# A post-norm decoder layer on one core: head pairs of fp32r products in row halves, wide stack loads, a reordered head and close

## The chip, the cores and the metric

The kernel runs on one core of a Trainium2 chip, once per launch. Its engines work side by side, each through its own queue in order: TensorE (PE; PEld are its weight loads), VectorE (DVE), ScalarE (ACT), GpSimd (POOL) and SyncE (SP), which here issues DMAs. They are kept in step by semaphores that the code waits for and raises by hand. The metric is the device time of one execution in microseconds, the median of several runs.

## The reference

There are B = 4 sequences of S = 512 rows of E = 256, all float32. Cut to what is computed, with `ln` a layernorm over the last axis without weights:

```python
qh, kh, vh = x @ Wq, x @ Wk, x @ Wv                    # 16 heads of depth 16
dist = max(q_norm - 2 * qh @ kh.T + k_norm, 0)         # per head, 512 x 512
scores = exp(-gamma[h] / sqrt(16) * dist)              # no softmax
scores = where(triu(k=1), scores, 0)
x = ln(x + (scores @ vh) @ Wo)
c = ctx_1024                                           # (4, 512, 256)
x = ln(x + (x + tril(c @ c.T) @ x))
x = ln(x + fake_fp8(x) @ fake_fp8(weight).T + bias)
```

`fake_fp8(t)` scales the whole tensor by 448 over its largest absolute value, rounds to fp8 and scales back, so the last product needs the largest value over all four sequences.

## The kernel before

The work on the four sequences is pipelined by hand. Each engine has a function `period(n, ...)`; period n holds the scores of sequence n, the preparation of sequence n+1 (transposes of x and the projections) and the close of sequence n−1 (output projection, layernorm, product with the context's gram matrix, layernorm, transposes of the result `x2`). A head of the program prepares sequence 0, period 0 has no close, period 3 has no preparation, and after it the close of the last sequence stands alone. A tail then quantises x2, multiplies, takes the row statistics and stores. The order of work on each engine is the order in which the functions are written; nothing is reordered at run time.

**Stacks and distances.** A head's negative exponent is one matmul, k_stack times q_stack, since the norms of q and k stand in the stacks as further rows. float32 is held there as three bf16 pieces: six blocks of 16 rows for the products of pieces, six norm rows and rows of ones, 128 rows in all. The pieces of the projections are made by ScalarE (L679 to L687) and VectorE (L901, L906), stored to `piece_dram` (L263) and loaded back in another shape: six loads of 16 partitions for each of q and k and for each half of the heads.

```python
for r, i in enumerate(pieces):
    sp.dma_start(stack[r * D:(r + 1) * D, c * HC:(c + 1) * HC, :], src[i]).then_inc(stack_ld[c], 16)
```

The norms go the same way through `norm_dram` (L287 out, L295 back). All of these DMAs are issued by SP in order, and `distances(b, p)` waits at p = 0 and p = 4 for those of its half. It makes a pair of heads in three parts (L447 to L454): one head's blocks of 512, 384 and 128 columns into `s_ps[0]`, the other's into `s_ps[1]`, and both heads' 256 columns into `z_ps`. ScalarE takes the exponential of each part (L706, L708), VectorE clamps it (L920), GpSimd masks it (L1229, L1232), and `attend` multiplies by v (L469), four heads at a time.

**Around them.** `attend_context` is L498, `context_gram` L437 in plain f32, the projections L380 in fp32r with a high and a low part (three passes of 512 columns per half of the contraction), `project_out` L483, `x2_transposed` L508. The layernorms add on VectorE (L932), take bn_stats row by row (L937) and bn_aggr (L942), get the reciprocal root from GpSimd (`rstd`, L1247) and are written by VectorE (L976). GpSimd also adds the bias to x2 (`x2b`, L1251).

**Head and tail.** In the head VectorE makes the clamp bounds (L1071 to L1073) before it splits x and the weights (L888, L893). The largest value over partitions is GpSimd's `partition_all_reduce` (L1329). In the tail ScalarE scales the rows for the residual (L853), TensorE puts them into a bank by a product with the identity (L645), and the quantised product adds to it (L651); GpSimd subtracts for three sequences (L1334) and VectorE for the last (L1206).

## Time and profile before

| | us |
|---|---|
| median of 3 runs | 288.58 |
| lowest and highest run | 288.24, 290.68 |
| the profiled execution, its span | 289.5 |
| busy in the span: TensorE, VectorE, ScalarE, GpSimd | 209.2, 183.6, 151.0, 125.0 |
| DMA | 29.71 MB, 103 GB/s on average |

The span is the profiled execution's time from its first to its last recorded instruction; for that execution no other time is given, so it stands against the median of the runs directly. A busy share is an average over stages with different limits: the first window (to 47.6 us) is the head up to the first distances, then come periods 0 to 3 (to 86.8, 138.7, 188.1 and 228.2), the close of the last sequence (to 255.3, from the output projection to the scale of the quantisation) and the tail.

### The profile page before, as it was taken

What the parts mean: (1) busy time and instruction counts of PE and PEld (TensorE: products, weight loads), DVE (VectorE), ACT (ScalarE), POOL (GpSimd) and SP (SyncE); (2) the same over time, 40 slices, a digit from 0 to 9 for tenths busy, and PEclk for the clock granted to TensorE, in tenths of its full rate; (3) what the DMA queues carried; (4) which work ended last, traced back from release to release, by engine and by line L of the source; (5) the groups of instructions that cost most, each with busy time, mean ns of one, the idle gap of its engine ahead of it and who ended that gap; (6) DMA issues with size and microseconds to landing.
All of it is one profiled execution on the core that took longest, in us unless ns stands there. A gap on an engine that the chain in (4) does not pass through costs nothing.

```text
span 289.5 us, 4196 instructions
## 1 busy us (share of the span) xinstructions
PE 209.2 (72%) x1364; PEld 129.7 (45%) x1364; DVE 183.6 (63%) x347; ACT 151.0 (52%) x248; POOL 125.0 (43%) x191
## 2 busy tenths in 40 slices
PE   0249974839599969895899989699979854215670
PEld 0238551513238646542676654384644543104440
DVE  4964535872913857982277898349896166179962
ACT  1307644956909764882667688286564200072084
POOL 8900000860953245357243435736586412207341
PEclk9999998977969999999799999999999979556967
DMA  6700894949959700596992049799010000000044
GB/s 181 237 0 0 200 138 156 142 82 212 240 164 141 113 2 0 163 152 177 214 149 45 0 155 145 174 183 170 7 69 1 0 2 0 0 0 1 0 145 145
DMA packets 26993, 29.71 MB, mean 103 GB/s; under 512 B 2528, under 2 KB 24800, under 8 KB 26976
## 3 DMA queue, kind: packets, MB, share of 16 engines
q1 hardware_dynamic: 25888, 28.46, 47.8%
q10 hardware_dynamic: 1088, 1.05, 1.1%
q8 instruction: 8, 0.13, 0.2%
q14 instruction: 9, 0.07, 0.1%
HBM read 20.72 MB, written 8.78 MB: 102 GB/s over the span
## 4 chain that ended last, share of the span: by engine, by line
PE 40%; DVE 18%; DMA 18%; SPq 8%; issue 5%; ACT 4%; POOL 4%; POOLq 0%; ACTq 0%; DVEq 0%
PE o_ps L469 9%; DMA norm_dram<-n_piece 8%; PE m_ps L498 7%; SPq L277 7%; DMA k_stack<-norm_dram 6%; PE s_ps L453 6%; PE m_ps L483 4%; PE m_ps L380 3%; PE m_ps L406 3%; DVE e_sb L1064 3%; DMA piece_dram<-piece 2%; PE s_ps L380 2%; DVE e_sb L1062 2%; PE m_ps L437 2%; DVE x L976 1%
## 5 line engine op out<-in xcount | busy, mean ns | idle before, releaser
L1229 POOL TENSOR_SCALAR_AFFINE_SELECT e_sb<-e_sb 128x384 f32<-128x384 f32 x64 | 48.2, 753 | 84.3 <-DVE e_sb L920 84.3
L920 DVE TENSOR_SCALAR e_sb<-e_sb,clamp_hi,clamp_lo 128x1280 f32<-128x1280 f32 x64 | 60.8, 979 | 35.8 <-ACT e_sb L708 35.6
L706 ACT ACTIVATE e_sb<-s_ps 128x1024 f32<-128x1024 f32 x64 | 63.2, 1039 | 23.5 <-PE s_ps L453 17.2
L453 PE MATMUL s_ps<-q_stack,k_stack 128*128 128x512 bf16 (+2 forms) x192 | 38.6, 326 | 17.5 <-DMA k_stack<-norm_dram 16.1
L469 PE MATMUL o_ps<-e_sb,v_sb 128*32 128x128 f32 (+3 forms) x512 | 44.6, 482 | 3.8 <-ACT oT L714 2.5
L453 PEld LDWEIGHTS s_ps<-q_stack,k_stack 128*128 128x128 bf16 x192 | 17.0, 102 | 34.8 <-DMA k_stack<-norm_dram 13.4
L1232 POOL TENSOR_SCALAR_AFFINE_SELECT e_sb<-e_sb 128x128 f32<-128x128 f32 x64 | 28.2, 441 | 0.0
L469 PEld LDWEIGHTS o_ps<-e_sb,v_sb 128*32 128x32 f32 x512 | 15.5, 118 | 26.7 <-issue 19.2
L1247 POOL TENSOR_TENSOR rstd<-var_eps,neg_half 128x2 f32<-128x2 f32 x16 | 12.8, 969 | 33.6 <-DVE var_eps L946 26.5
L708 ACT ACTIVATE e_sb<-z_ps 128x512 f32<-128x512 f32 x32 | 19.8, 618 | 11.3 <-PE z_ps L453 11.3
L498 PE MATMUL m_ps<-x,gram 128*128 128x256 f32 x80 | 19.9, 408 | 6.0 <-DVE x L976 3.4
L498 PEld LDWEIGHTS m_ps<-x,gram 128*128 128x128 f32 x80 | 16.0, 204 | 9.4 <-issue 6.9
L437 PE MATMUL m_ps<-cT 128*128 128x512 f32 (+3 forms) x64 | 18.3, 440 | 0.0
L483 PE MATMUL m_ps<-wo_sb,oT 128*128 128x256 f32 x64 | 15.2, 383 | 0.8 <-ACT oT L714 0.8
L976 DVE TENSOR_SCALAR x<-y,mean_var,rstd 128x256 f32<-128x256 f32 x32 | 12.3, 444 | 5.0 <-POOL rstd L1247 4.3
L645 PE MATMUL s_ps<-x2b,ident 128*128 128x256 f32 x16 | 6.3, 484 | 11.1 <-ACT x2b L853 11.1
L437 PEld LDWEIGHTS m_ps<-cT 128*128 128x128 f32 x64 | 10.6, 190 | 7.6 <-issue 4.4
L741 ACT ACTIVATE x2T<-m_ps 128x512 f32 (+1 forms) x4 | 2.4, 598 | 21.3 <-PE m_ps L508 21.3
L483 PEld LDWEIGHTS m_ps<-wo_sb,oT 128*128 128x128 f32 x64 | 11.6, 190 | 2.5 <-issue 1.0
L937 DVE BATCH_NORM_STATS2 stats<-y 128x6 f32<-128x256 f32 x32 | 12.0, 419 | 0.9
L453 PE MATMUL z_ps<-q_stack,k_stack 128*128 128x256 bf16 x64 | 12.6, 279 | 0.0
L726 ACT ACTIVATE gram<-m_ps 128x512 f32<-128x512 f32 (+1 forms) x12 | 6.3, 526 | 11.7 <-PE m_ps L437 11.7
(153 smaller groups left out, 394.2 us busy)
## 6 DMA issues: line engine op xcount, KB each, us to landing
piece_dram<-piece SPq DMA_DIRECT2D x16, 384.0 KB, 2.6
q_stack<-piece_dram SPq DMA_DIRECT2D x48, 128.0 KB, 4.1
k_stack<-piece_dram SPq DMA_DIRECT2D x48, 128.0 KB, 6.4
x_in<-in_x SPq DMA_DIRECT2D x4, 512.0 KB, 7.2
c_in<-in_ctx SPq DMA_DIRECT2D x4, 512.0 KB, 8.4
x_res<-in_x SPq DMA_DIRECT2D x4, 512.0 KB, 7.6
out_x<-x2b SPq DMA_DIRECT2D x8, 256.0 KB, 2.1
norm_dram<-n_piece SPq DMA_DIRECT2D x16, 24.0 KB
```

Source lines behind the costliest of these rows:

```text
L277: sp.dma_start(stack[r * D:(r + 1) * D, c * HC:(c + 1) * HC, :], src[i]).then_inc(stack_ld[c], 16)
L437: last = mm(m_ps[i % 2][:, at:at + w], cT[:, k, j * P:(j + 1) * P], cT[:, k, j * P:S], start=(k == 0), stop=(k == C - 1))
L453: last = mm(dst, k_stack[:, n, j * P:(j + 1) * P], q_stack[:, n, 0:w], start=True, stop=True)
L469: last = mm(o_ps[32 * q:32 * q + 32, 0:w], v_sb[:, j, head(GROUP * g + q), :], e_sb[:, slot, KEY_AT[j]:KEY_AT[j] + w], start=(g % 2 == 0 a ...
L483: last = mm(m_ps[p][:, (t % 2) * E:(t % 2 + 1) * E], oT[:, c, t * P:(t + 1) * P], wo_sb[:, c, :], start=(c == 0), stop=(c == C - 1))
L498: last = mm(m_ps[p][:, (t % 2) * E:(t % 2 + 1) * E], gram[:, at:at + P], x1[:, j, :], start=(j == 0), stop=(j == t))
L706: act_fn(e_sb[:, slot + i, 0:2 * S], s_ps[i][:], ACT.Exp).then_inc(exp_done, 1)
L708: act_fn(e_sb[:, slot:slot + 2, 2 * S:PACK], z_ps[:].rearrange("p (h s) -> p h s", h=2), ACT.Exp).then_inc(exp_done, 1)
L920: nc.vector.tensor_scalar(e, e, clamp_hi[:, head(h):head(h) + 1], clamp_lo[:, head(h):head(h) + 1], ALU.min, ALU.max).then_inc(clamped, 1)
L976: nc.vector.tensor_scalar(dst[:, t, :], y[:, t, :], mean_var[:, t, 0:1], rstd[:, t:t + 1], ALU.subtract, ALU.mult).then_inc(normed, 1)
L1229: g.affine_select(out=blocks, in_=blocks, compare_op=ALU.is_gt, fill=0.0, base=0, pattern=[[0, 3], [-1, P]], channel_multiplier=1)
L1232: g.affine_select(out=block0, in_=block0, compare_op=ALU.is_gt, fill=0.0, base=0, pattern=[[-1, P]], channel_multiplier=1).then_inc(masked, 1)
```

## The change

The stacks become fp32r with two pieces instead of three bf16 ones: three blocks of 16 rows and four norm rows, 52 rows. Two heads of a pair stand in the two row halves of the stacks (partitions 0 to 51 and 64 to 115), and their products alternate between the halves. The high piece is stored twice by one broadcast DMA and the rest once, so that a load takes 48 partitions at a time. Each distance pair keeps its 2560 columns, in another order: two blocks of 512, one of 256, two of 384, two of 128, one of 256. x is loaded once, into the buffer that also serves as residual.

In the order of the work: x comes first in SP's queue, the weights of q and k go through ScalarE's queue, the clamp bounds are made later, and 26 and 4 transposes of the identity (`warmed`) run ahead of the first projection. The last attend of a sequence moves behind the first distances of the next one; the x2 transposes move to the end of the period, ahead of the gram; `attend_context` is split. In the close more such transposes (`idled`) stand in TensorE's queue, the product with the gram goes in two halves, and the largest value is found by VectorE, a transpose and a product with a row of ones, in place of GpSimd's. bn_stats is fed two rows interleaved, and bn_aggr is dropped. In the tail the residual is put into the banks by a scaled identity, eight matmuls of 512 columns ahead of the quantised ones, and the subtraction is done by GpSimd for even sequences and by VectorE for odd ones. A power on constants is run by GpSimd in the head.

SP's queue in a steady period, before (a stack load has 16 partitions, 8 heads and 512 columns; norm rows come behind the loads of the first half):

```order
L263 DMA piece_dram<-piece 128x1536 x2
L277 DMA q_stack<-piece_dram 16x8x512 x6
L277 DMA k_stack<-piece_dram 16x8x512 x6
L300 DMA x_res<-in_x 128x4x256
L304 DMA x_in<-in_x 128x4x256
L287 DMA norm_dram<-n_piece 8x1536 x4
L295 DMA q_stack<-norm_dram 3x8x512
L295 DMA k_stack<-norm_dram 3x8x512
```

And after, from the second half's stores on:

```order
L283 DMA piece_dram<-piece 128x2x512
L289 DMA piece_dram<-piece 128x512
L314 DMA norm_dram<-n_piece 8x1024 x4
L324 DMA k_stack<-norm_dram 2x4x512 x2
L324 DMA q_stack<-norm_dram 2x4x512 x2
L305 DMA k_stack<-piece_dram 48x2048 x2
L305 DMA q_stack<-piece_dram 48x2048 x2
```

Twelve narrow loads became four wide ones per half, the norm rows stand ahead of the second half's loads, and the loads of x are gone from here.

TensorE at the end of the last period with scores, before (L437 is the gram, L469 an attend, L483 the output projection):

```order
L437 MATMUL m_ps<-cT 128x512 x2
L437 MATMUL m_ps<-cT 128x384 x2
L437 MATMUL m_ps<-cT 128x128 x2
L437 MATMUL m_ps<-cT 128x256 x2
L469 MATMUL o_ps<-e_sb,v_sb 32x512 x4
L469 MATMUL o_ps<-e_sb,v_sb 32x384 x4
L469 MATMUL o_ps<-e_sb,v_sb 32x256 x4
L469 MATMUL o_ps<-e_sb,v_sb 32x128 x4
L483 MATMUL m_ps<-wo_sb,oT 128x256 x8
```

After, at the seam of two periods (L600 are the x2 transposes, L491 the gram, L498 the first distances of the next sequence, L541 the attend):

```order
L600 MATMUL m_ps<-ident,x 128x128 x8
L491 MATMUL m_ps<-cT 128x512 x2
L491 MATMUL m_ps<-cT 128x384 x2
L491 MATMUL m_ps<-cT 128x128 x2
L491 MATMUL m_ps<-cT 128x256 x2
L498 MATMUL s_ps<-q_stack,k_stack 128x512 x2
L498 MATMUL z_ps<-q_stack,k_stack 128x256
L498 MATMUL s_ps<-q_stack,k_stack 128x384 x2
L498 MATMUL s_ps<-q_stack,k_stack 128x128 x2
L498 MATMUL z_ps<-q_stack,k_stack 128x256
L541 MATMUL o_ps<-e_sb,v_sb 32x512 x4
```

The x2 transposes come in ahead of the gram, and the attend now follows the next sequence's distances.

TensorE in the close, before (L498 the product with the gram, L508 the x2 transposes, L645 and L651 the tail):

```order
L483 MATMUL m_ps<-wo_sb,oT 128x256 x8
L498 MATMUL m_ps<-x,gram 128x256 x10
L508 MATMUL m_ps<-ident,x 128x128 x8
L645 MATMUL s_ps<-x2b,ident 128x256
L651 MATMUL s_ps<-wqT,e_sb 128x256 x2
```

And after (L605 are the idle transposes, L567 and L574 the halves of the product, L731 and L733 the largest value):

```order
L555 MATMUL m_ps<-wo_sb,oT 128x256 x8
L605 MATMUL s_ps<-ident 128x128 x14
L567 MATMUL m_ps<-x,gram 128x256 x3
L567 MATMUL z_ps<-x,gram 128x256 x2
L567 MATMUL o_ps<-x,gram 128x256 x2
L574 MATMUL z_ps<-x,gram 128x256
L574 MATMUL o_ps<-x,gram 128x256 x2
L605 MATMUL s_ps<-ident 128x128 x22
L600 MATMUL m_ps<-ident,x 128x128 x8
L605 MATMUL s_ps<-ident 128x128 x4
L731 MATMUL o_ps<-ident,fin 1x128
L733 MATMUL z_ps<-square 128x1
```

Forty transposes of nothing new came in, and the product is in two groups, the first of which needs only half of the normalised rows.

The core of the diff:

```diff
-Q_PIECE = (0, 0, 0, 1, 1, 2)
-K_PIECE = (0, 1, 2, 0, 1, 0)
+TOP_AT = (slice(0, 2), slice(0, 3, 2))
+REST_AT = (slice(2, 3), slice(1, 2))
...
-            def store(pb, u):
-                sp.dma_start(piece_dram[cell_of(pb, u)].rearrange("a p i s -> p (a i) s"), piece[:, u]).then_inc(piece_st[u], 16)
+            def top_out(pb, u):
+                sp.wait_ge(piece1, 4 * pb + u + 1)
+                sp.dma_start(piece_dram[cell_of(pb, u)].rearrange("a i p s -> p (a i) s")[:, TOP_AT[u % 2], :],
+                             piece[:, u, 0:1, :].bitcast(F32).to_broadcast([P, 2, S])).then_inc(piece_st[u], 16)
+            def rest_out(pb, u):
+                sp.wait_ge(rest_dve, 4 * pb + u + 1)
+                sp.dma_start(piece_dram[cell_of(pb, u)].rearrange("a i p s -> p (a i) s")[:, REST_AT[u % 2], :],
+                             piece[:, u, 1:2, :].bitcast(F32)).then_inc(piece_st[u], 16)
...
-                for r, i in enumerate(pieces):
-                    sp.dma_start(stack[r * D:(r + 1) * D, c * HC:(c + 1) * HC, :], src[i]).then_inc(stack_ld[c], 16)
+                for z in range(2):
+                    sp.dma_start(stack[HALF * z:HALF * z + NORM, c * QUAD + heads.start:c * QUAD + heads.stop, :].bitcast(F32),
+                                 src[z][:, heads, :]).then_inc(landed or stack_ld[c], 16)
...
+            def product(dst, p, h, j):
+                w, n = P * (j + 1), stacked(2 * p + h)
+                rows = slice(HALF * h, HALF * h + ROWS)
+                return mm(dst, k_stack[rows, n, j * P:(j + 1) * P], q_stack[rows, n, 0:w], start=True, stop=True)
...
-                    for h, j in ((i, 3), (i, 2), (i, 0)) if i < 2 else ((0, 1), (1, 1)):
-                        w, n = P * (j + 1), head(2 * p + h)
-                        dst = s_ps[h][:, KEY_AT[j]:KEY_AT[j] + w] if i < 2 else z_ps[:, h * w:(h + 1) * w]
-                        last = mm(dst, k_stack[:, n, j * P:(j + 1) * P], q_stack[:, n, 0:w], start=True, stop=True)
+                for h in range(2):
+                    product(s_ps[0][:, h * S:(h + 1) * S], p, h, 3).then_inc(a_mm, 1)
+                product(z_ps[:, 2 * P:4 * P], p, 1, 1).then_inc(z_half, 1)
+                for h in range(2):
+                    product(s_ps[1][:, h * S:h * S + 3 * P], p, h, 2)
+                for h in range(2):
+                    product(s_ps[1][:, h * S + 3 * P:(h + 1) * S], p, h, 0).then_inc(b_mm, 1)
+                product(z_ps[:, 0:2 * P], p, 0, 1).then_inc(z_mm, 1)
...
+            def idled(times):
+                for _ in range(times):
+                    tr(s_ps[1][:, 0:P], ident[:], ident[:])
...
+            warmed(26)
+            x_transposed(0, 0, False)
+            x_transposed(0, 1, False)
+            warmed(4)
+            project_first(first_bank[0])
...
-                for t in range(2):
-                    last = nc.vector.bn_stats(stats[:, 2 * p + t, :], rows[:, t, :])
+                rows = y[:, 2 * p:2 * p + 2, :].rearrange("p t e -> p e t")
+                nc.vector.bn_stats(stats[:, p, :], rows).then_inc(seen, 1)
...
-            g.partition_all_reduce(fin[:, 6:10], amax[:, 0:B], P, bass.bass_isa.ReduceOp.max).then_inc(amax_all, 1)
+            tr(banks[5][0:1, 0:P], fin[:, 0:1], ident[:]).then_inc(amax_row, 1)
+            mm(banks[4][:, 0:1], ones_row, top, start=True, stop=True).then_inc(amax_spread, 1)
...
-                    mm(banks[n][:, t * E:(t + 1) * E], ident[:], x2b[:, 2 * n + t, :], start=True, stop=False)
+                mm(banks[n][:, :], ident_s, x2b[:, 2 * n:2 * n + 2, :], start=True, stop=False)
```

## Rows read from the trace of the kernel before

**Rows 1.** Page part 4: shares of the chain that ended last, by engine.

```profile
PE 40%; DVE 18%; DMA 18%; SPq 8%; issue 5%; ACT 4%; POOL 4%; POOLq 0%; ACTq 0%; DVEq 0%
```

**Rows 2.** Windows by stage: from:to, us; PE, PEld, DVE, ACT, POOL busy; granted clock; DMA share.

```profile
0.00:47.60 47.60, 24.17 (x112) 17.89 (x112) 28.33 (x40) 19.00 (x39) 14.26 (x15) 1.00 0.52 124
47.60:86.80 39.20, 30.66 (x212) 12.74 (x212) 22.12 (x25) 24.08 (x34) 22.65 (x36) 0.78 0.82 173
86.80:138.70 51.90, 44.37 (x328) 27.99 (x325) 34.19 (x63) 33.50 (x56) 23.07 (x41) 1.00 0.61 113
138.70:188.10 49.40, 45.92 (x325) 29.20 (x326) 34.29 (x63) 33.10 (x55) 23.27 (x41) 0.97 0.64 120
188.10:228.20 40.10, 36.64 (x285) 22.41 (x285) 27.42 (x51) 24.44 (x39) 23.38 (x41) 1.00 0.41 78
228.20:255.30 27.10, 11.85 (x44) 9.31 (x44) 11.72 (x38) 0.60 (x1) 6.17 (x7) 0.76 0.00 1
255.30:289.50 34.20, 15.56 (x64) 10.18 (x64) 25.56 (x68) 16.25 (x24) 12.19 (x11) 0.70 0.17 62
```

**Rows 3.** Timeline of the head: start, us, engine, operation, [idle before <-releaser].

```profile
4.22 3.53 DVE L1071 TENSOR_SCALAR clamp_lo<-fin 128x16 f32<-128x16 f32 x1
...
18.57 0.79 PE L380 MATMUL s_ps<-xT_high,wq_high 128*128 128x512 f32 x1 [8.93 <-DVE wk_low L893]
```

**Rows 4.** Timeline, PE at the start of periods 2 and 3.

```profile
138.70 0.55 PE L453 MATMUL s_ps<-q_stack,k_stack 128*128 128x512 bf16 x2 [3.98 <-DMA k_stack<-norm_dram]
...
188.07 0.55 PE L453 MATMUL s_ps<-q_stack,k_stack 128*128 128x512 bf16 x2 [2.29 <-DMA k_stack<-norm_dram]
```

**Rows 5.** Chain that ended last, in order of time: start, us, what.

```profile
18.57 6.89 PE s_ps L380 x18
...
37.85 7.34 DMA norm_dram<-n_piece
...
54.37 7.96 DMA k_stack<-norm_dram
...
101.28 2.79 PE m_ps L380 x12
...
107.45 4.59 PE m_ps L498 x20
...
136.38 2.10 DMA k_stack<-norm_dram
...
220.58 4.51 PE m_ps L437 x16
...
235.26 6.26 PE m_ps L498 x20
...
245.71 2.36 POOL x2b L1251
248.31 5.75 issue
...
276.09 1.04 ACT x2b L853
...
278.83 0.85 PE m_ps L645 x2
```

**Rows 6.** Groups by line and form: busy, mean ns of one, idle before, releaser.

```profile
L706 ACT ACTIVATE e_sb<-s_ps 128x1024 f32<-128x1024 f32 x64 | 63.2, 1039 | 23.5 <-PE s_ps L453 17.2 <-PE o_ps L469 6.3
...
L708 ACT ACTIVATE e_sb<-z_ps 128x512 f32<-128x512 f32 x32 | 19.8, 618 | 11.3 <-PE z_ps L453 11.3
...
L1247 POOL TENSOR_TENSOR rstd<-var_eps,neg_half 128x2 f32<-128x2 f32 x16 | 12.8, 969 | 33.6 <-DVE var_eps L946 26.5 <-issue 7.1
```

**Rows 7.** Windows of 1.4 and 2 us, columns as in group 2, then GB/s.

```profile
29.80:31.20 1.40, 0.83 (x7) 0.49 (x5) 0.14 (x1) 1.40 (x6) 0.00 (x0) 1.00 1.02 408
36.00:38.00 2.00, 1.44 (x10) 1.02 (x9) 0.76 (x2) 0.97 (x2) 0.00 (x0) 1.00 1.13 140
236.00:238.00 2.00, 2.00 (x6) 1.62 (x5) 0.17 (x2) 0.00 (x0) 0.00 (x0) 0.50 0.03 8
```

1031 lines of the change are left out of this document (518 added, 513 removed).

## The prediction

> **What bounds the kernel now.** I read the chain that ended last first: TensorE holds 40% of it, DMA and SP's queue 26% together, VectorE 18%, and "issue", time in which nothing visible holds the engine, 5% [rows 1]. So no engine bounds the whole; the stages do, one by one. The windows by stage [rows 2] are the frame of the sum. In the head (0 to 47.6 us) TensorE is busy for half the time. In period 0 (to 86.8) the DMA share is 0.82 and the clock only 0.78. In periods 1 and 2 TensorE is busy for 44.37 of 51.90 and 45.92 of 49.40 us: there it is the bound, and waits are what can be had beside fewer columns. Period 3 is the same with less in it. The close (228.2 to 255.3) has no exponentials and leaves every engine idle more than half the time, at a clock of 0.76; that is latency, one step after the other. The tail is VectorE (25.56 of 34.20) with TensorE behind it at 0.70.
>
> The single waits come from the timeline and the chain. The head: VectorE spends 3.53 us on a 128x16 operation, the first of three alike, and TensorE's first projection waits 8.93 us for VectorE, until 18.57 [rows 3]. Then a small norm transfer takes 7.34 us, and one back 7.96, where the same one takes 2.10 when nothing is ahead of it [rows 5]. TensorE stands idle for the norm rows of the next batch at the start of period 2 for 3.98 us and of period 3 for 2.29 [rows 4]. In the close there is one hole of 5.75 us of "issue" before GpSimd's reduction over the partitions, right behind a bias add of 2.36 us on the same engine [rows 5].
>
> **The change, stage by stage.** Each term is against the profiled execution's span of 289.5 us.
>
> Head. Three things move. (a) The three clamp operations leave the front of VectorE's queue, x is SP's first transfer, and the projection weights go through ScalarE's queue: the first projection starts when x is transposed and split. TensorE had waited 8.93 us on VectorE alone [rows 3], so without that wait it starts at 9.64; x first in the queue instead of second gives another 0.6: near 9.0 instead of 18.57, −9.6. Two weight loads are now issued ahead of ScalarE's first pass, which waits for x anyway. (b) 26 and 4 filler transposes run ahead of it. The 18 projection matmuls took 6.89 us, 0.383 each, where 12 of the same size took 2.79, 0.2325 each, in a period at full clock [rows 5]; at that rate 4.2, −2.7. (c) From there to the first distances it took 22.1 us (25.46 to 47.6). What has to run now: four passes of about 0.65 each (piece, rest, norm piece, norm rest; a 128x512 pass of ScalarE is 0.618 [rows 6]), 2.6; stores of some 0.77 MB at the 408 GB/s that stores reach [rows 7], 1.9; the first heads' loads, 3 (768 KB per stack half at between the 140 GB/s of 16-partition loads and 408 [rows 7] is 1.9 to 5.5, and only the first heads are needed); one norm transfer that the loads don't hide, 2.1 [rows 5]; 0.2 of semaphores. That is 9.8, −12.3. Together −24.6: first distances at 23.0. Between the ends: 20, if the loads run at the stores' rate and the norms hide; 30, if the norm store still takes 7.34 and the loads 140 GB/s.
>
> Period 0. The stacks now come in 8 wide loads per batch instead of 24 narrow ones, and the norms of the second half aren't behind them. The floor is then ScalarE: 16 pieces of 1.039 and 8 of 0.618 are 21.6 [rows 6]; pieces and squares of batch 1 add 8 of 0.62, 5.0, evictions 1.9, and I keep 3.5 for the gaps, 32.0 against 39.20: −7.2. The second half's stacks should land 12 to 15 us after the first distances, and distances 4 come up after 4 x 2.7 = 11: about even. If they land late, up to +4; without the gaps −3.5.
>
> Periods 1 and 2. The idle 3.98 and 2.29 go [rows 4], −6.3: in the order the next batch's norms stand before two context transposes, an attend, eight x2 transposes and the gram's 4.51 us [rows 5], which is more than the two transfers of 2.10. The half 0 loads go out even before that. GpSimd's 7.1 us "issue" ahead of its first power [rows 6] goes to the head, where a power is now run on nothing: TensorE had other work then, so I take a third, −2.5 (bounds 0 and −3.5). Distances: a pair is 2560 columns; at 0.2325 per 512 this is 1.16 us in one pass after another, and 0.58 if the two row halves ran fully beside each other. No row of before shows two row halves, so I take 0.95, nearer to the serial row; −0.21 x 8 x 2 = −3.4 (bounds 0 and −9.3). New waits: the norms of the next batch stand behind distances 7 and wait for VectorE's last rest, with the attend and both transposes queued behind them; the x2 transposes wait for the last normalised rows, with the gram, the next period's distances and thus ScalarE behind them. Two passes of about 0.62 and their semaphores, 1.45 per period, +2.9 (bounds 0 and +10). The two-row statistics take two aggregates per pass away and leave the elements the same: nothing, since VectorE is busy for 34 of 50 us. The last attend of a batch now stands behind distances 0 of the next, where its 16 matmuls cover ScalarE's first exponentials; nothing, as long as TensorE bounds the stage. Together −9.3.
>
> Period 3. It has no preparation, so only the distances count: −0.21 x 8 = −1.7.
>
> Close. The reduction over partitions goes from GpSimd to two VectorE reductions, one transpose and one matmul: 5.75 of "issue" [rows 5] become about 2.0, −3.7. The bias add, 2.36 [rows 5], no longer stands before it in GpSimd's queue, −1.8 (some of it is under the largest value's own pass). Fillers ahead of the context product: 20 matmuls at 6.26 become 4.59, as in period 1 [rows 5], −1.7; the output projection's 16 gain about as much by the clock, −1.7. Its halves overlap with the layernorm's, and the aggregates leave the chain, −2.7. Together −11.6, 27.1 to 15.5. Bounds: −6 without the clock's two terms and half of the overlap, −14.
>
> Tail. The scaled copy of the residual on ScalarE, 1.04 for the last [rows 5], is gone, and identity times residual, 0.85 per batch for four [rows 5], runs ahead of the quantised rows as eight wide matmuls: −1.0 −3.4. The subtraction is shared between GpSimd and VectorE, which gives VectorE one pass more ahead of the third batch, +0.7. Together −3.7 (bounds 0 and −6).
>
> Sum: −24.6 −7.2 −9.3 −1.7 −11.6 −3.7 = −58.1, a span of 231.4. The median of the runs, 288.58, is 0.9 below the profiled span; I carry that over: **230.5 us**. A measurement of this kernel tells about 1% from no change.
>
> **Rivals.**
> (1) The transfers still hold TensorE. More bytes move than before (stacks stored twice and in fp32), and a transfer of some KB may still wait behind 768 KB ones: the row against the change is 7.34 and 7.96 us for such a one [rows 5]. For it: SP's queue stays in order. Against it: the norms are now ahead of the loads of their half. If the period starts wait 4 us each (three of them), and period 0 another 3 in the middle: +15, 245.5.
> (2) The fillers don't hold the clock. In the close TensorE was busy for all of a 2 us window and was granted 0.50, the 1.2 GHz level [rows 7], so the clock was at its lower level there with the engine at work. Then the close and the head lose the terms put down to the clock: 1.7 + 1.7 + 2.7, and some 1.5 of the tail: +7.6, and up to 2 of transposes on the path: 238. The Trainium skill, "TensorE: Matmul & The Clock Gate", Part 4 (PE-mode transpose), says that a transpose doesn't count as activity for the clock the way a matmul does; by that rule these fillers, all transposes, would do nothing, and the time would be this rival's. No row of before shows the clock after transposes alone.
> (3) The halves run fully beside each other: a pair takes 0.58, −0.37 x 32 = −11.8, of which ScalarE takes back a quarter: 221. The Trainium skill, "TensorEngine Tiling (Array Packing)", Theoretical Speedup, gives up to 2x for a contraction of at most 64; no row here shows it, and I have put my term between.
> (4) The slower side: products of 52 fp32r rows in a half go at the rate of plain f32. The gram's 16 f32 matmuls, also 2560 columns, take 4.51 [rows 5]: a pair would take 4.5 instead of 0.95, +114 over 32 pairs, of which TensorE's idle time swallows some 8: 336. It decides from +58.1/32 = 1.8 per pair on, a pair of 2.8. Against it: the projections are fp32r already, and go at 0.2325 per 512 columns.
>
> **How the numbers follow.** Forecast 0.50, rival 1 0.20, rival 2 0.13, rival 3 0.14, rival 4 0.03. The first four are all far below 288: faster by over 1% 0.96, the same 0.01 for a mixture nobody listed, slower 0.03. The forecast's own range, from the bounds of the head (−3, +7), period 0 (−3.5, +4) and the rest, is 222 to 240. The range 217 to 248 takes in rivals 1 to 3 with about 4 us of their own uncertainty, and leaves out rival 4 and the pile-up of the upper bounds.
>
> **What would show it.** In the changed profile: the first distances between 20 and 30 us; no wait over 1 us for norm_dram at a period's start; a pair's six s_ps and two z_ps matmuls in about 0.95; the granted clock at 1.00 from the close's context product on; the stretch from the last output projection to the quantised rows' scale near 15 us. I would be wrong above all if the head were not shortened by 20 (its stores and loads run beside three other large transfers), or if a steady period stayed at 50, which the new waits of TensorE would then have to show.

## The result and the profile after

The changed kernel takes 250.22 us (median of 4, 249.35 to 250.91) against 289.63 before in the same series: a ratio of 0.862, interval 0.856 to 0.868. Forecast were 230.5 and a range of 217 to 248: the sign and most of the mechanism held, the size did not, and the time lies above the range. A ratio and its interval compare the means of a kernel's executions without those that fell into a slower state, so it can differ from the quotient of the medians.

The page's part 4 of the changed kernel, the chain by engine. Against [rows 1] DMA and SP's queue fell from 26% to 11%, and TensorE rose from 40 to 56%:

```profile
PE 56%; DVE 15%; DMA 9%; issue 6%; ACT 6%; POOL 4%; SPq 2%; ACTq 1%; DVEq 0%; POOLq 0%
```

Its windows by the same stages, columns as in [rows 2] and GB/s last:

```profile
0.00:24.50 24.50, 18.58 (x106) 14.49 (x106) 15.78 (x26) 13.17 (x26) 7.24 (x12) 1.00 0.74 212
24.50:66.50 42.00, 32.13 (x216) 18.97 (x217) 21.46 (x31) 26.51 (x38) 17.65 (x36) 0.88 0.89 231
66.50:114.10 47.60, 45.26 (x326) 29.78 (x326) 30.55 (x46) 30.05 (x49) 18.77 (x36) 0.96 0.71 170
114.10:160.20 46.10, 43.79 (x327) 29.11 (x326) 31.16 (x46) 30.43 (x50) 22.16 (x41) 1.00 0.64 161
160.20:202.00 41.80, 38.35 (x318) 24.63 (x317) 26.39 (x39) 25.53 (x41) 26.45 (x46) 1.00 0.22 40
202.00:219.70 17.70, 14.93 (x94) 13.14 (x95) 12.05 (x31) 0.64 (x2) 6.06 (x6) 1.00 0.00 1
219.70:248.10 28.40, 13.12 (x51) 6.58 (x49) 22.68 (x45) 11.93 (x20) 10.30 (x10) 0.75 0.22 74
```

Each window beside its counterpart gives the balance: head 24.5 (before 47.6), period 0 42.0 (39.2), period 1 47.6 (51.9), period 2 46.1 (49.4), period 3 41.8 (40.1), close 17.7 (27.1), tail 28.4 (34.2). The last attend of a sequence, 2.3 us, now stands behind the next one's first distances; like for like, period 0 is 44.3 and period 3 is 39.5. So one stage got worse, the one in which the DMA share is 0.89 and TensorE is busy for 32 of 42 us. The timeline of TensorE there has two waits; the profile finds no releaser for the second (its "issue"):

```profile
44.40 0.80 PE L498 MATMUL s_ps<-q_stack,k_stack 52*128 52x512 f32 x2 [4.33 <-DMA q_stack<-norm_dram]
66.53 0.80 PE L498 MATMUL s_ps<-q_stack,k_stack 52*128 52x512 f32 x2 [4.48 <-issue]
```

These are the distances of sequence 0's second half and the first ones of sequence 1. Ahead of the second, SP's queue issues the norm loads of sequence 1 from 62.90 on, after waiting 9.4 us for their stores. The chain, in order of time, leads to them through SP's transfers:

```profile
10.30 3.05 PE s_ps L410 x12
...
16.32 4.95 DMA norm_dram<-n_piece
...
26.29 7.73 DMA piece_dram<-piece
...
35.77 8.59 DMA q_stack<-norm_dram
...
219.66 1.16 ACT e_sb L945
```

(219.66 is the end of the close, the first quantising pass.) A norm transfer of 16 KB takes 8.59 us; in SP's queue it stands right behind the stack loads of its half, issued up to 34.38. What stands around it is seen in windows of period 0:

```profile
28.00:32.00 4.00, 3.88 (x21) 2.40 (x19) 2.16 (x4) 3.52 (x6) 2.15 (x4) 0.88 1.07 394
36.00:40.00 4.00, 4.00 (x42) 2.48 (x34) 1.71 (x3) 2.27 (x4) 2.13 (x4) 1.00 1.07 186
50.00:54.00 4.00, 4.00 (x46) 2.16 (x45) 3.04 (x5) 3.10 (x5) 1.53 (x4) 1.00 1.04 168
58.00:60.00 2.00, 2.00 (x14) 1.33 (x16) 2.00 (x3) 1.73 (x4) 1.15 (x2) 1.00 1.06 404
```

All four have the DMA engines full (share over 1). In the first and the last the piece stores run, at some 400 GB/s; in the two between, the stack loads of 48 partitions, at 168 to 186, not far above the 140 of 16 partitions [rows 7]. The stacks of a half (of the heads) are 1.5 MB, some 8.6 us at such a rate. Period 0 moves 9.69 MB at 231 GB/s; before it was 6.77 MB.

The pair of distances, in period 2: the six s_ps and two z_ps products start at 118.97, and the next line at 119.95, so 0.98 us for a pair (forecast 0.95):

```profile
118.97 0.67 PE L498 MATMUL s_ps<-q_stack,k_stack 52*128 52x512 f32 x3
119.31 0.28 PE L498 MATMUL z_ps<-q_stack,k_stack 52*128 52x256 f32 x1
119.42 0.39 PE L498 MATMUL s_ps<-q_stack,k_stack 52*128 52x384 f32 x3
119.64 0.38 PE L498 MATMUL z_ps<-q_stack,k_stack 52*128 52x256 f32 x1
119.95 0.39 PE L456 MATMUL m_ps<-wv_high,xT_high 128*128 128x256 f32 x1
```

### The profile page after: what moved, and what is told of

It reads as the page before. It is cut to its first block, busy times and chain, and to the rows that moved or that the text cites. A ratio compares the mean times of both kernels' runs of the same rounds, so it can differ in the third digit from the quotient of the medians.

```text
span 248.1 us, 4081 instructions
## 1 busy us (share of the span) xinstructions
PE 206.2 (83%) x1429; PEld 136.7 (55%) x1429; DVE 160.1 (65%) x263; ACT 138.3 (56%) x225; POOL 108.6 (44%) x186
## 4 chain that ended last, share of the span: by engine, by line
PE 56%; DVE 15%; DMA 9%; issue 6%; ACT 6%; POOL 4%; SPq 2%; ACTq 1%; DVEq 0%; POOLq 0%
PE o_ps L541 12%; PE m_ps L491 7%; PE s_ps L498 7%; PE m_ps L555 6%; PE m_ps L456 4%; PE m_ps L590 4%; PE m_ps L410 4%; DMA q_stack<-norm_dram 3%; DMA piece_dram<-piece 3%; DVE x L1054 3%; DVE e_sb L1130 2%; POOL e_sb L1295 2%; DVE e_sb L1128 2%; ACT x2b L956 2%; DMA norm_dram<-n_piece 2%
## 5 line engine op out<-in xcount | busy, mean ns | idle before, releaser
L809 ACT ACTIVATE e_sb<-s_ps 128x1024 f32<-128x1024 f32 x32 | 33.1, 1034 | 24.8 <-PE s_ps L498 24.5
L541 PE MATMUL o_ps<-e_sb,v_sb 128*32 128x128 f32 (+3 forms) x512 | 39.3, 444 | 2.9 <-POOL e_sb L1298 2.9
L498 PE MATMUL s_ps<-q_stack,k_stack 52*128 52x512 f32 (+2 forms) x192 | 29.2, 368 | 12.2 <-DMA q_stack<-norm_dram 7.6
L498 PEld LDWEIGHTS s_ps<-q_stack,k_stack 52*128 52x128 f32 x192 | 20.4, 196 | 25.5 <-issue 15.4
L817 ACT ACTIVATE e_sb<-s_ps 128x1024 f32<-128x1024 f32 x32 | 33.6, 1050 | 0.0
L541 PEld LDWEIGHTS o_ps<-e_sb,v_sb 128*32 128x32 f32 x512 | 14.8, 111 | 24.7 <-issue 17.2
L1298 POOL TENSOR_SCALAR_AFFINE_SELECT e_sb<-e_sb 128x128 f32<-128x128 f32 x64 | 22.0, 344 | 0.0
L498 PE MATMUL z_ps<-q_stack,k_stack 52*128 52x256 f32 x64 | 21.6, 337 | 0.0
L491 PE MATMUL m_ps<-cT 128*128 128x512 f32 (+3 forms) x64 | 18.5, 440 | 0.9 <-ACT x2T L850 0.9
L1313 POOL TENSOR_TENSOR rstd<-var_eps,neg_half 128x2 f32<-128x2 f32 x16 | 12.6, 792 | 12.0 <-DVE var_eps L1033 12.0
L590 PE MATMUL m_ps<-x,gram 128*128 128x256 f32 x60 | 14.7, 386 | 0.0
L491 PEld LDWEIGHTS m_ps<-cT 128*128 128x128 f32 x64 | 10.5, 190 | 7.5 <-issue 4.9
L555 PEld LDWEIGHTS m_ps<-wo_sb,oT 128*128 128x128 f32 x64 | 11.6, 190 | 2.7 <-issue 1.0
L498 PEld LDWEIGHTS z_ps<-q_stack,k_stack 52*128 52x128 f32 x64 | 12.6, 197 | 0.8
L1054 DVE TENSOR_SCALAR x<-y,stats,rstd 128x256 f32<-128x256 f32 x32 | 12.3, 438 | 0.5 <-POOL rstd L1313 0.3
L1019 DVE TENSOR_TENSOR y<-m_ps,x2b 128x512 f32<-128x512 f32 x8 | 5.5, 692 | 10.3 <-PE m_ps L555 10.2
```

The costliest lines, as they stand in the source:

```text
L491: last = mm(m_ps[i % 2][:, at:at + w], cT[:, k, j * P:(j + 1) * P], cT[:, k, j * P:S], start=(k == 0), stop=(k == C - 1))
L498: return mm(dst, k_stack[rows, n, j * P:(j + 1) * P], q_stack[rows, n, 0:w], start=True, stop=True)
L541: last = mm(o_ps[32 * q:32 * q + 32, 0:w], v_sb[:, j, head(n), :], e_sb[:, slot, KEY_AT[j]:KEY_AT[j] + w], start=(g % 2 == 0 and j == 3), ...
L555: last = mm(m_ps[p][:, (t % 2) * E:(t % 2 + 1) * E], oT[:, c, t * P:(t + 1) * P], wo_sb[:, c, :], start=(c == 0), stop=(c == C - 1))
L590: last = mm(m_ps[0][:, (t % 2) * E:(t % 2 + 1) * E], gram[:, at:at + P], x1[:, j, :], start=(j == 0), stop=(j == t))
L809: act_fn(e_sb[:, slot:slot + 2, 0:S], s_ps[0][:].rearrange("p (h s) -> p h s", h=2), ACT.Exp).then_inc(exp_done, 1)
```

## The experiments

The medians of the kernel before differ by up to a per cent between the series, so a run is compared with those of its own series where it can be; the first and the third have no unedited run of the changed kernel. Theories at the start: period 0 is long because small transfers stand behind large ones in **SP's order**, or because the **transfers' own time** (bytes over rate; the expectations call this the volume theory) fills it.

**First series** (before: 291.43 us).

Norms of period 0 through ScalarE's queue:

```diff
-            norms_out(0, 1)                 # SP
+            norms_out(0, 1)                 # ScalarE, after x_transposed(1, 1)
-            norms_back(0, 1)                # SP, behind load(0, 3)
+            norms_back(0, 1)                # ScalarE, after pieces(1, 0)
...
+            norms_out(1, 0); norms_out(1, 1)  # ScalarE, after exps(0, 5)
+            norms_back(1, 0)                  # ScalarE, ahead of exps(0, 7)
```

> Only the queue of the small norm transfers in period 0 is changed (sequence 0's second half, out and back, and sequence 1 out with its first half back): ScalarE issues them instead of SyncE. Order theory: period 0 is 42.0 us because these transfers of some KB stand behind 1.5 MB of stack loads (8.6 us) and 1.5 MB of stores (3.9 us) in SyncE's queue. Then TensorE's wait of 4.48 us ahead of the first distances of sequence 1 goes, the wait of 4.33 ahead of the second half's distances shrinks by about 2 (the norms landed 2.3 behind the loads), and the time is 243 to 246. Volume theory: the DMA engines are full (0.89) and whichever queue is used the small transfers share them with the same bytes; the time is 249 to 251.

Measured: 250.72 us, ratio 0.8655 (0.857 to 0.874): no gain that can be told. Both waits did shrink, the first to 1.35 and the one ahead of sequence 1 to 0.94: in this kernel's timeline TensorE starts there at 61.93 and then stands for masks, since ScalarE's exponentials were behind its own wait for the norm store, which the chain shows at 7.62 us:

```profile
61.93 0.49 PE L502 MATMUL s_ps<-q_stack,k_stack 52*128 52x512 f32 x2 [0.94 <-DMA q_stack<-norm_dram]
65.43 1.08 PE L545 MATMUL o_ps<-e_sb,v_sb 128*32 128x512 f32 x4 [2.45 <-POOL e_sb L1334]
```

And the line of its chain on the norm store, start and duration:

```profile
50.85 7.62 DMA norm_dram<-n_piece
```

Of the 4.6 us by which sequence 1 starts earlier, 0.9 are left at the next transposes of x (80.27 for 81.18), and they go in a wait of 1.00 for norm rows at the start of period 2 (114.24).

Order in SP's queue is thus not all that makes a small transfer slow: on a queue of its own it still takes 7.62 us while the engines are full (DMA share 1.00 in this stretch). The Trainium skill, DMA: Bandwidth & Descriptors, section Queues, rings and completion order, says that a transfer's completion is reported only once the earlier writes of its engines are through, whatever their queue. The 7.62 us agrees with that, but plain sharing of full engines could give it too, and no run here separates the two.

Context and Wo later:

```diff
-            sp.dma_start(c_in[:], ...)      # ahead of top_out(0, 2)
-            sp.dma_start(wo_sb[:], ...)
...
             norms_back(0, 1)
+            sp.dma_start(c_in[:], ...)
+            sp.dma_start(wo_sb[:], ...)
```

> The loads of the context (512 KB) and of Wo (256 KB) are issued behind the second half's stacks and norms of sequence 0 instead of ahead of its stores. Order theory: what stands in front in the queue delays the first wait of period 0 (4.33 us), 768 KB at 200 to 400 GB/s is 2 to 4 us; some of it comes back in the second wait, which has the same bytes ahead of it: 247.5 to 249. Volume theory: the bytes have to pass before the second wait in either place, 249.5 to 250.5. If the context is now too late for its transposes, 251 to 253.

Measured: 250.66 us, ratio 0.8644 (0.855 to 0.874): no gain that can be told, as the volume theory had it. In its profile the first wait shrank to 2.48 and the second to 3.72, and sequence 1 started at 64.82.

Loads of the upper half on ScalarE's queue:

```diff
-                for z in range(2):
+                for z in range(1):                       # period 0 only
                     sp.dma_start(stack[HALF * z:...], src[z]...)
...
+            act.dma_start(stack[HALF:HALF + NORM, ...], src[1])   # after exps(0, 2), ctx_transposed(0)
```

> In period 0 the stack loads of the upper row half go through ScalarE's queue and those of the lower half through SyncE's, so that both halves are in flight at once. If a load of 48 partitions is held at some 180 GB/s by what one row half can take, 1.5 MB come in about 5 us instead of 8.6, twice on the way to a wait: 243 to 246. If the rate is that of the engines or of the packets, the same 180 GB/s and 249 to 252 (ScalarE's four issues cost it about 2 us). The Trainium skill, SBUF - State Buffer, section on issuing two DMAs to hit both halves, says that two transfers on the two halves were only 6% faster together; by that rule the second result.

Measured: 249.82 us, ratio 0.8542 (0.843 to 0.865). The ratio rests on two of the four runs (247.66 and 247.86; the others took 251.78 and 252.58), and its interval is open to a gain of 2% and to none. While the loads ran, the engines moved 172 to 237 GB/s, better than 168 to 186 but far from double. The Trainium skill, SBUF — State Buffer, section "Can I just issue two DMAs to hit both halves?", gives 6% for two at once; the rates here are 2 to 27% up.

No fillers:

```diff
-            warmed(26)
...
-            warmed(4)
...
-                    idled(14)     # and idled(22), idled(4), idled(8)
```

> All filler transposes are left out (26 and 4 in the head, 14, 22, 4 and 8 in the close); nothing of the result changes. If they hold the clock: the head's projections go back to 0.38 us each instead of 0.25 (18 of them, +2.5), and the close's products, transposes and the tail's products run at the lower level (+3 to +4): 255 to 257, and the granted clock of the close falls from 1.00 to about 0.75. If transposes do nothing for the clock, as the Trainium skill says in TensorE: Matmul & The Clock Gate, Part 4: 249 to 250.5, and the clock as before.

Measured: 255.52 us, ratio 0.8772 (0.866 to 0.889), about 5 above the three beside it by the medians, though the intervals overlap. In the head nothing but transposes runs on TensorE ahead of the first projections. The granted clock reads 1.00 there in both kernels, so the products' own times are what tells. With the fillers they go at the full-clock rate of 0.2325 [rows 5], two products of 512 columns in 0.46 us (from one line to the next):

```profile
8.40 0.62 PE L423 MATMUL s_ps<-xT_high,wk_low 128*128 128x512 f32 x2
8.86 0.63 PE L426 MATMUL s_ps<-xT_low,wk_high 128*128 128x512 f32 x2
```

Without them two take 0.85:

```profile
8.67 1.05 PE L423 MATMUL s_ps<-xT_high,wk_low 128*128 128x512 f32 x2
9.52 1.05 PE L426 MATMUL s_ps<-xT_low,wk_high 128*128 128x512 f32 x2
```

In the close, the window from 215 to 227 us, without fillers:

```profile
215.00:227.00 12.00, 9.25 (x20) 5.03 (x21) 9.21 (x22) 4.87 (x5) 4.60 (x2) 0.57 0.01 1
```

The same window of the changed kernel:

```profile
215.00:227.00 12.00, 9.98 (x40) 5.55 (x40) 10.25 (x23) 4.87 (x5) 4.92 (x3) 1.00 0.00 0
```

The granted clock is 0.57 there without the transposes and 1.00 with them, and without them the chain has the residual products on it (3.70 us for the same eight with them):

```profile
220.52 6.39 PE s_ps L735 x8
```

Transposes do raise and hold the clock in this kernel, against the sentence of the Trainium skill, TensorE: Matmul & The Clock Gate, Part 4. The close's context product is at full clock without them too (1.53 us for the first six, as with them), and over the close (201.3 to 219.6) the granted clock is 0.89 without them, not the expected 0.75; what they save is the stretch behind it, and 1.8 us in the head (first distances at 24.53, and 26.33 without).

**Second series** (before: 290.74 us), with the unedited kernel beside the edits.

> The changed kernel itself, unedited, as the yardstick for the runs beside it on this chip: 0.862 of the kernel before, some 250 us.

Measured: 251.87 us, ratio 0.879 (0.867 to 0.891). The ratios of this series rest on two low runs of the kernel before (284.61 and 287.38), so its edits are better set beside these 251.87 us than beside the ratios of other series.

Norms of sequence 1 ahead of the second half's stores:

```diff
                 load(pb, 1, False)
-                for u in range(2, 4):
-                    top_out(pb, u)
-                    rest_out(pb, u)
                 norms_out(pb, 0)
                 norms_out(pb, 1)
                 norms_back(pb, 0)
+                for u in range(2, 4):       # pb == 1 only
+                    top_out(pb, u)
+                    rest_out(pb, u)
```

> In period 0 the norms of sequence 1 go out and come back on SyncE's queue ahead of the stores of its second half instead of behind them. Nothing else changes. Volume theory (what TensorE waits for in period 0 is the sum of the transfers that stand ahead, stores at some 400 GB/s and stack loads at some 180): 1.5 MB of stores no longer stand ahead, 3.9 us; TensorE's wait of 4.48 us ahead of the first distances of sequence 1 falls to under 1, and the time by 3 to 4.5 us against the changed kernel beside it. Rival: a small transfer's landing is reported only once the other writes of its engines are through, whatever its place (on ScalarE's own queue it took 7.6 us too); then the wait stays and the time is within 1 us.

Measured: 253.24 us, ratio 0.8837 (0.867 to 0.900): no gain, although the wait did go, against the rival by which it would stay. So it was the norm rows, behind the stores of the second half, that the second wait was for. The next thing was late, x of sequence 2 at the end of SP's queue:

```profile
64.80 0.50 PE L502 MATMUL s_ps<-q_stack,k_stack 52*128 52x512 f32 x2 [0.66 <-issue]
82.14 0.69 PE L399 MATMUL m_ps<-ident,x2b 128*128 128x128 f32 x2 [5.14 <-DMA x2b<-in_x]
```

The high piece stored once:

```diff
-                             piece[:, u, 0:1, :].bitcast(F32).to_broadcast([P, 2, S]))
+                             piece[:, u, 0:1, :].bitcast(F32))
...
-                    sp.dma_start(stack[HALF * z:HALF * z + NORM, ...], src[z][:, heads, :])
+                    for at, n in (((0, D), (D, 2 * D)), ((0, 2 * D), (2 * D, D)))[u % 2]:
+                        sp.dma_start(stack[HALF * z + at:HALF * z + at + n, ...], src[z][0:n, heads, :])
```

> The high piece is stored once instead of twice (512 KB instead of 768 KB for each of q and k and each half of the heads; 4 MB less over the kernel), and loaded in two transfers of 32 and 16 partitions per row half instead of one of 48; the result is the same. If the stored bytes are what fills period 0, each batch of stores on its path is 1.3 us shorter, three of them, -2 to -4 us. If the loads set the pace, their rate decides: at the same 180 GB/s nothing, and if narrower loads are slower (16 partitions moved 140 GB/s before), +2 to +5.

Measured: 248.71 us, ratio 0.868 (0.852 to 0.885), 3.2 below the yardstick by the medians, as expected, though the intervals overlap. Both waits are shorter, though the loads are narrower (32 and 16 partitions):

```profile
45.25 0.63 PE L499 MATMUL s_ps<-q_stack,k_stack 52*128 52x512 f32 x2 [2.46 <-DMA q_stack<-norm_dram]
65.44 0.50 PE L499 MATMUL s_ps<-q_stack,k_stack 52*128 52x512 f32 x2 [3.26 <-issue]
```

The loads by themselves:

```diff
             sp.wait_ge(out_st, 16 * (B * T // 2))
+            go((lo, pair[0]))
+            go((lo, pair[0]), (up, pair[1]))
+            go((lo, pair[0]), (up, pair[1]), (lo2, pair[0]), (up2, pair[1]))
+            go((mid, rows8[0:96]))
+            go((mid, rows8[0:96]), (mid2, rows8[96:192]))
+            go((full, rows8[0:128]), (full2, rows8[128:256]))
+            go(*narrow)
```

> The changed kernel, and behind its last output seven groups of stack loads, each alone on the queue and waited for: (1) 48 partitions of 8 KB, 384 KB; (2) both row halves, 768 KB, as in the kernel; (3) both halves for both stacks, 1.5 MB; (4) 96 partitions in one transfer, 768 KB; (5) two of those, 1.5 MB; (6) two of 128 partitions, 2 MB; (7) six of 16 partitions, 768 KB. The span grows by their sum. If what one row half can take sets a load's rate, groups 2 and 3 run at some 180 GB/s (3 goes in 8.5 us and a latency of 2), and group 5, with the same bytes in transfers that reach both halves, takes about half as long, near 4 to 5. If it is the 8 KB pieces or the memory's side, 5 takes as long as 3. Narrow loads: 140 GB/s or less, 5.5 or more for 768 KB.

SP's queue behind the output; each line is the first issue of a group, which waits for the group before:

```profile
247.33 0.34 SPq L393 DMA_DIRECT2D q_stack<-piece_dram  x1
251.64 0.80 SPq L393 DMA_DIRECT2D q_stack<-piece_dram  x2
258.50 0.77 SPq L393 DMA_DIRECT2D q_stack<-piece_dram  x2
...
269.72 0.30 SPq L393 DMA_DIRECT2D q_stack<-piece_dram  x1
275.18 0.30 SPq L393 DMA_DIRECT2D q_stack<-piece_dram  x1
...
283.56 0.34 SPq L393 DMA_DIRECT2D q_stack<-piece_dram  x1
...
290.79 1.24 SPq L393 DMA_DIRECT2D q_stack<-piece_dram  x3
```

So the first six groups take 4.31, 6.86, 11.22 (halves: 384, 768, 1536 KB), 5.46, 8.38 (96 partitions: 768, 1536 KB) and 7.23 us (128 partitions, 2 MB). The step from 768 to 1536 KB costs 4.36 us in halves, 180 GB/s, and 2.92 in transfers of 96 partitions, 269 GB/s. The group of two 96-partition loads was expected at 4 to 5 us, half of the one in halves; it takes three quarters. The rates while the engines are full, first in halves, then with 96 partitions, then in the last group of 16 partitions each:

```profile
260.00:264.00 4.00, 0.00 (x0) 0.00 (x0) 0.00 (x0) 0.00 (x0) 0.00 (x0) 0.50 1.00 176
276.00:280.00 4.00, 0.00 (x0) 0.00 (x0) 0.00 (x0) 0.00 (x0) 0.00 (x0) 0.50 0.96 250
292.00:296.00 4.00, 0.00 (x0) 0.00 (x0) 0.00 (x0) 0.00 (x0) 0.00 (x0) 0.50 1.05 135
```

With nothing else running, the rate of the loads goes up with the partitions that one transfer covers. One thing else differs: a load of a half reads every second 8 KB of DRAM, a load of 96 partitions reads them all in a row. The loads of 16 partitions do so too and are the slowest, which speaks against the order in DRAM as the cause; no run takes the two apart.

**Third series** (before: 289.59 us).

One load of 96 partitions. The lower half's rows end at partition 63 and the upper half's begin at 64; rows 0 to 11 are zero in k:

```diff
-piece_dram = nc.dram_tensor("piece_dram", [B * 2 * C, BLOCKS, P, S], F32).ap()
+piece_dram = nc.dram_tensor("piece_dram", [B * 2 * C, 2 * D, BLOCKS, QUAD, S], F32).ap()
...
+                for i in ((0, 1), (0, 2))[u % 2]:
+                    sp.dma_start(cell[i], piece[:, u, 0, :].bitcast(F32)).then_inc(piece_st[u], 16)
...
-                for z in range(2):
-                    sp.dma_start(stack[HALF * z:HALF * z + NORM, ...], src[z][:, heads, :])
+                src = piece_dram[cell_of(pb, u)].rearrange("a r i h s -> (a r i) h s")
+                sp.dma_start(stack[HALF - NORM:HALF + NORM, ...], src[:, heads, :])
...
-                rows = slice(HALF * h, HALF * h + ROWS)
+                rows = (slice(0, HALF), slice(HALF, HALF + ROWS))[h]
```

> The stacks are laid out so that a load is one transfer of 96 neighbouring partitions (rows 16 to 111, both row halves) instead of two of 48; the stores are three of 256 KB instead of one of 512 and one of 256. Bytes and results are the same; the lower half contracts 64 rows, 12 of them zero in k. By the lone transfers of the probe 1.5 MB take 8.38 us this way and 11.22 in halves. Volume theory (period 0 lasts as long as its transfers): two batches of loads on its path, -2.8 each, 4 to 6 us less before the first distances of sequence 1 (66.5 becomes 61 to 63) and 244 to 247 us; part is given back where x for sequence 2, at the end of the queue, is late. Rival: period 0 is bound by something else by now, 249 to 251.

Measured: 243.38 us, ratio 0.845 (0.835 to 0.855), below the changed kernel's 0.862 with its 0.856 to 0.868, and a little more than expected. The first wait is gone, and the second is shorter, although the first distances come later than in the changed kernel (27.66 for 24.53):

```profile
61.79 0.64 PE L498 MATMUL s_ps<-q_stack,k_stack 64*128 64x512 f32 x3 [1.30 <-issue]
```

The edit also changes how the pieces lie in DRAM and stores them in three parts, of the same bytes.

The same with the order mended in three places:

```diff
+                if more:
+                    rows_in(pb + 1)
                 load(pb, 2, False)
                 load(pb, 3, False)
                 norms_back(pb, 1)
-                if more:
-                    rows_in(pb + 1)
```

To this come the two reorderings of the earlier runs (context and Wo later, norms first).

> Wide loads as in the run beside it; moreover context and Wo behind the second half's stacks of sequence 0, norms of sequence 1 ahead of the stores of its second half, and x of the next sequence ahead of the second half's loads. Alone the two reorderings gave nothing that could be measured, since x at the end of the queue then came late (TensorE waited until 82.1 us for it). If the queue's order is a cost once that is mended, this is 2 to 4 us below the wide loads alone: 240 to 244. If all that counts is the bytes, the same as the wide loads alone.

Measured: 244.02 us, ratio 0.844 (0.835 to 0.854): the same as the wide loads alone, as the volume theory had it.

Six more products per pair, alternating or in runs:

```diff
+                for h in (0, 1, 0, 1, 0, 1):        # or (0, 0, 0, 0, 1, 1)
+                    product(s_ps[0][:, h * S:(h + 1) * S], p, h, 3)
-                for h in range(2):
+                for h in (0, 1):                    # or (1, 0)
                     product(s_ps[0][:, h * S:(h + 1) * S], p, h, 3).then_inc(a_mm, 1)
```

> Each distance pair is given six more products of 512 columns (copies of its first two, same result), in alternating row halves. A pair now takes 0.98 us for 2560 columns, where 512 columns one after another are 0.2325: 1.16. If neighbours in different halves run fully beside each other, the six cost 0.7 us per pair, 32 pairs some 22 us; if they only hide each other's starts, 1.2 to 1.4 per pair, some 40 us.

> The same six copies per pair, but in runs of one row half (four of the first, then two of the second). One after another: 1.4 us per pair, some 45 us. If it takes as long as the alternating order, the halves give nothing; the difference between the two is what they give.

Measured: 267.09 and 269.26 us (one run each). TensorE's timeline, a pair and the line behind it, alternating:

```profile
127.93 1.36 PE L498 MATMUL s_ps<-q_stack,k_stack 52*128 52x512 f32 x9
...
129.62 0.38 PE L456 MATMUL m_ps<-wv_high,xT_high 128*128 128x256 f32 x1
```

The same place with the copies in runs:

```profile
127.85 0.96 PE L498 MATMUL s_ps<-q_stack,k_stack 52*128 52x512 f32 x6
128.65 0.27 PE L498 MATMUL z_ps<-q_stack,k_stack 52*128 52x256 f32 x1
128.65 0.85 PE L498 MATMUL s_ps<-q_stack,k_stack 52*128 52x512 f32 x6
...
129.68 0.38 PE L456 MATMUL m_ps<-wv_high,xT_high 128*128 128x256 f32 x1
```

A pair takes 1.69 and 1.83 instead of 0.98. The alternating six cost 0.71, 0.118 each, half of the 0.2325 of one after another [rows 5]: the halves run fully beside each other. In runs it should have been 1.4 if order mattered; it is 0.85. The z_ps product of the second half starts there at 128.65, ahead of the last products of 512 columns, which all stand before it in the code: a half does not wait for the other's turn. All three fit one sum, the columns of the busier half at 0.2325 per 512 plus a constant: 1280 columns 0.58 + 0.40, 2816 columns 1.28 + 0.41, 3328 columns 1.51 + 0.32. Some 0.2 of the 0.3 to 0.4 stands at the end of a pair: its last 256 columns take 0.31 until the next line starts (119.64 to 119.95), where the rate gives 0.12. Why, no run here shows.

**Fourth series** (before: 288.98 us): the yardstick, the order alone with loads in halves, and the version with both.

> The changed kernel itself again, the yardstick for the two runs beside it: some 250 us, TensorE waits of about 4.3 and 4.5 us in period 0.

> The queue's order alone, all three places at once (context and Wo behind the second half's stacks, norms of sequence 1 ahead of the second half's stores, x of the next sequence ahead of the second half's loads), with the loads in halves as in the changed kernel. If the order was a cost that only x at the end of the queue hid, the wait ahead of sequence 1 goes without a new one behind it: 3 to 5 us below the yardstick. If only the transfers' own time counts, within 1.5 us of it.

> Wide loads and the order together, on the same chip as the yardstick: 5 to 8 us below it by the profile of the first run of this version (242.7 against 248.1).

Measured: 252.11 us (0.8755, 0.869 to 0.882), 249.25 (0.863, 0.859 to 0.867) and 242.29 (0.836, 0.829 to 0.843). The order alone gives 2.9 us, between what the two theories had said; with wide loads as well it is 9.8, more than the 5 to 8 expected, so here the wide loads are worth 7.0. The order alone still has both waits:

```profile
45.60 0.80 PE L502 MATMUL s_ps<-q_stack,k_stack 52*128 52x512 f32 x2 [3.38 <-DMA q_stack<-norm_dram]
65.48 0.49 PE L502 MATMUL s_ps<-q_stack,k_stack 52*128 52x512 f32 x2 [1.66 <-issue]
```

In the last version there is none; its period 0, from the first distances at 27.0 to those of sequence 1:

```profile
27.00:59.60 32.60, 30.34 (x208) 18.54 (x212) 21.42 (x31) 26.19 (x38) 14.63 (x27) 0.91 0.82 240
```

It is 9.4 us shorter than in the changed kernel; the head is 2.5 longer (24.5 there), which takes part of it back. This version has the lowest ratio of the study, 0.836 of the kernel before.

## Why the prediction was wrong, step by step

The span was forecast at 231.4 and is 248.1, 16.7 too low. By terms:

| term | forecast | measured |
|---|---|---|
| head | −24.6 | −23.1 |
| period 0 | −7.2 | +2.8 |
| periods 1 and 2 | −9.3 | −7.6 |
| period 3 | −1.7 | +1.7 |
| close | −11.6 | −9.4 |
| tail | −3.7 | −5.8 |
| sum | −58.1 | −41.4 |

**The step that failed** is the one on period 0: "The second half's stacks should land 12 to 15 us after the first distances, and distances 4 come up after 4 x 2.7 = 11: about even. If they land late, up to +4". TensorE came to distances 4 after 15.6 us and could start them after 19.9, and a second wait of 4.48 stood at the period's end, of which the text says nothing. I had priced the loads in the head with 1.9 to 5.5 us per 768 KB and let "the floor is then ScalarE" stand for period 0 without adding up what must be moved there: stores and loads of sequence 0's second half and of sequence 1's first half, the stores of its second, the context and Wo, with some other loads 9.69 MB in 42.0 us with the engines at 0.89. The premise beside it was wrong as well: "the norms of the second half aren't behind them". In SP's queue they stand right behind the loads of their half, and the first wait ended on them, some 2 us after the loads; those of sequence 1's first half stand behind the stores of the second, and the second wait was for these. The runs show the cause from three sides: fewer stored bytes shorten both waits (and some 3 us of the time by the medians), the lone loads go at 180 GB/s, and loads of 96 partitions take the first wait away and leave 1.30 of the second, which goes with the order. With both the stage lasts 32.6 us. The forecast's 32.0 still had the last attend in it; like for like the stage is 34.9, so some 3 us of the miss stay when both waits are gone (the granted clock of that stage is 0.91), and what they are no run shows. The order of the queue is a smaller part, 2.9 us with the loads in halves and all three places mended, and nothing that can be told with the wide loads. Two of the places were tried alone, the third (x earlier) was not: with the norms first x came late. Moving the norms to ScalarE's queue instead left masks behind a blocked ScalarE.

**Rival 1** named this ("the transfers still hold TensorE") with another shape: three waits of 4 us at period starts and 3 in period 0. There are two, both in period 0 (4.33 and, at its end, 4.48), and none over 1 us at the starts of periods 2 and 3. Its time, 245.5, came nearest of all, in part by luck: the two waits come to 8.8 of its 15, and the rest of the miss has other causes, in the close, in period 3 and in the step from span to time. Its chance of 0.20 was too low. What the text held against it, that the norms are now ahead of the loads of their half, is not so in the code. The row for it, DMA share 0.82 in period 0 before [rows 2], stood in the first paragraph of the prediction, and I used it only to say what bounded that stage.

**The head** held in sum, partly by luck: first distances at 24.5 (23.0 forecast). The first projection started at 7.7, earlier than 9.0, and 12 projections took 3.05, near the full-clock rate of the forecast. A gap between the first six and these took that gain back, and the norms' way, 4.95 us out and some 3 back for the forecast's 2.1, cost the rest.

**Periods 1 and 2** held within 2 us: the waits of 3.98 and 2.29 [rows 4] are gone, and so is the "issue" ahead of the first power: GpSimd's group of L1313 has only "DVE var_eps" as releaser. The pair's 0.98 was forecast as 0.95, a size between the serial row and rival 3, right by luck: the six-copies runs show rival 3's mechanism (halves fully beside each other), and a constant of some 0.4 us per pair, which no text had, fills the gap.

**Period 3** is +1.7 for −1.7, of which 2.3 is the attend that I had moved in words and left in period 0 in the sum; like for like −0.6.

**The close** is short by 2.2: the output projection takes 3.71 us for 16 in both kernels (228.19 3.71 and 201.99 3.71 in their chains), so it was no slower before, and my 1.7 for the clock there was worth nothing; the context product fell to 4.56 as said. **The tail** is 2.1 better than said. **Rival 2** falls with the run without fillers: the clock drops without them, and they are worth about 5 us by the medians. **Rival 4** did not come about: a pair takes 0.98, not 4.5.

**Span and time.** I carried 0.9 us over from the span to the median, in the wrong direction: the profiled execution of the changed kernel has a span of 248.1 and a time of 249.83, so the time lies 1.7 above the span. That is 2.6 of the 19.7 us by which the time was missed.

## What to carry to other kernels

Where one stage has its transfers packed closer than the others, add up its bytes, each kind at the rate of a row of the same shape, and set that sum beside the engines' sums: a floor that leaves DMA out is no floor. Here a load went faster the more partitions one transfer covered, so lay tiles out so that one transfer covers both halves. And when a wait is taken away and nothing is gained, look for what is late next before giving the theory up: two reorderings that gave nothing alone gave 3 us together with a third. Before a wait is called gone, read in the code what stands ahead of it in its queue.

## What the runs showed of the hardware

- With nothing beside them, transfers of 48 partitions, one per half, moved 180 GB/s, those of 96 partitions 269 (768 KB more in 4.36 and 2.92 us), and those of 16 partitions 135 in a full stretch; whether the order of the source in DRAM has a part in it is not shown. Piece stores of 128 partitions moved about 400; two queues for the halves gave 172 to 237.
- A transfer of 32 KB took 7.62 us on a queue of its own while the DMA engines were full (share 1.00).
- Products of 52 rows in two row halves ran fully beside each other, 0.118 us per 512 columns for 0.2325, and products of one half started ahead of earlier ones of the other; a group of eight costs 0.3 to 0.4 us more.
- Transposes kept the granted clock at 1.00 where it was 0.57 without them (215 to 227 us), and in the head transposes alone brought the first products to 0.46 us for two of 512 columns, for 0.85 without the fillers.
